# A graph layer with a residual norm: the diagonal as an input, and overflow maxima taken once

## The edit

The host lays the adjacency's diagonal out as an array of its own, 128 rows of 32 numbers, and the kernel loads that in place of single elements of the adjacency. The arrays `rest`, `valid` and `ends` hold all 32 tiles; the maxima that each batch took over them (`ovr`, `ovk`, `ove`) are gone, and the three reductions at the end read the whole arrays. `rest` and `valid` become bf16. Two buffers of the slow path move from `junk` into `G`.

```diff
-    [[], ["p0"], ["r1", "mn"], ["p1", "sm"], ["r2", "d0", "p2", "d1"], ["r3", "lt"], ["ovr", "v16", "v32"], ["rank"], ["code", "ovk"], []],
-    [[], ["offc", "end"], ["ge"], ["ove", "R"], [], [], ["einf", "s1"], ["hit"], ["hk"], ["red", "sh", "i0"]],
+    [[], ["p0"], ["r1", "mn"], ["p1", "sm"], ["r2", "d0", "p2", "d1"], ["r3", "lt"], ["v16", "v32"], ["rank"], ["code"], []],
+    [[], ["offc", "end"], ["ge"], ["R"], [], [], ["einf", "s1"], ["hit"], ["hk"], ["red", "sh", "i0"]],
...
-        rest = sb("rest", [P, NT, KW])
+        rest = sb("rest", [P, T, KW], BF16)
...
-        valid = sb("valid", [P, NT, KEYS])
+        valid = sb("valid", [P, T, KEYS], BF16)
...
-        end4 = sb("end4", [P, NT])
+        ends = sb("ends", [P, T])
...
-            act.dma_start(adj_d[:], bass.AP(tensor=adj.tensor, offset=0, ap=[[T * (N + 1), P], [N + 1, T]]),
-                          allow_slow_non_contiguous=True).then_inc(diag_loaded, 16)
+            act.dma_start(adj_d[:], adj_own).then_inc(diag_loaded, 16)
...
-                if op == "ovr":
-                    after("r3")
-                    done(dve.tensor_tensor(ov_r[:, 0:nb, :], ov_r[:, 0:nb, :], rest[:, 0:nb, :], ALU.max))
...
-                if op == "ovk":
-                    done(dve.tensor_tensor(ov_k[:, 0:nb, :], ov_k[:, 0:nb, :], own[:, :, I_KEY + 7:I_KEY + KW:8], ALU.max))
...
-                if op == "ove":
-                    done(dve.tensor_tensor(ov_e[:, 0:nb], ov_e[:, 0:nb], end4[:, 0:nb], ALU.max))
...
-            dve.tensor_reduce(flag_f[:, 0:1], ov_k[:], AX.XY, ALU.max)
-            dve.tensor_reduce(flag_f[:, 3:4], ov_r[:], AX.XY, ALU.max)
-            dve.tensor_reduce(flag_f[:, 1:2], ov_e[:], AX.X, ALU.max).then_inc(flag_s, 1)
+
+            dve.tensor_reduce(flag_f[:, 0:1], valid[:, :, 7:KW:8], AX.XY, ALU.max)
+            dve.tensor_reduce(flag_f[:, 3:4], rest[:], AX.XY, ALU.max)
+            dve.tensor_reduce(flag_f[:, 1:2], ends[:], AX.X, ALU.max).then_inc(flag_s, 1)
...
+        "adj_own": _np.diagonal(adj).reshape(P, n // P),
```

More of the change, by code:

```diff
@@ L62, in wait, with gnn_layer @@
         eng.wait_ge(s, v)
-def gnn_layer(nc, x, turned_x, adj, turned_w, out):
+def gnn_layer(nc, x, turned_x, adj, adj_own, turned_w, out):
     N, D = x.shape
@@ L157, in gnn_layer @@
         J = sb("J", [P, T, CH], I32)
-        ov_r = sb("ov_r", [P, NT, KW])
-        ov_k = sb("ov_k", [P, NT, 2])
-        ov_e = sb("ov_e", [P, NT])
         einf = sb("einf", [P, T, 4])
         G = sb("G", [P, GR, CH, ROW])
-        junk = sb("junk", [P, 4, D])
+        junk = sb("junk", [P, 2, D])
         junk_a = sb("junk_a", [P, 2, D], BF16)
@@ L252, in gnn_layer @@
         sm = sb("sm", [P, 4])
-        u_d = [junk[:, k, :] for k in range(2)]
-        y_d, x_d = [junk[:, 2 + k, :] for k in range(2)]
+        u_d = [G[:, 0, k, 0:D] for k in range(2)]
+        y_d, x_d = [G[:, 1, k, 0:D] for k in range(2)]
         turn_ps, nrow_ps = pack_ps
@@ L657, in _ @@
             last.then_inc(bits_done, 1)
-            dve.memset(ov_r[:], 0.0)
-            dve.memset(ov_k[:], 0.0)
-            dve.memset(ov_e[:], 0.0)
             def kept(t):
@@ L743, in lists @@
                     after("p2")
-                    without(2, rest[:, 0:nb, :])
+                    without(2, rest[:, t0:t1, :])
                 if op == "lt":
@@ L748, in lists @@
                     done(dve.tensor_tensor(below[:, 0:nb, :], level(0), second, ALU.is_lt))
-                if op == "ovr":
-                    after("r3")
-                    done(dve.tensor_tensor(ov_r[:, 0:nb, :], ov_r[:, 0:nb, :], rest[:, 0:nb, :], ALU.max))
                 if op == "v16":
                     after("lt")
-                    done(dve.scalar_tensor_tensor(out=valid[:, 0:nb, 0:KW], in0=level(0), scalar=LO, in1=below[:, 0:nb, :],
+                    done(dve.scalar_tensor_tensor(out=valid[:, t0:t1, 0:KW], in0=level(0), scalar=LO, in1=below[:, 0:nb, :],
                                                   op0=ALU.is_ge, op1=ALU.mult))
                 if op == "v32":
-                    done(dve.tensor_scalar(valid[:, 0:nb, KW:KEYS], own[:, :, I_KEY + KW:I_KEY + KEYS], LO, None, ALU.is_ge))
-                if op == "ovk":
-                    done(dve.tensor_tensor(ov_k[:, 0:nb, :], ov_k[:, 0:nb, :], own[:, :, I_KEY + 7:I_KEY + KW:8], ALU.max))
+                    done(dve.tensor_scalar(valid[:, t0:t1, KW:KEYS], own[:, :, I_KEY + KW:I_KEY + KEYS], LO, None, ALU.is_ge))
                 if op == "rank":
@@ L764, in lists @@
                                                 keep[:, 0:nb, :].rearrange("p j k -> p (j k)"),
-                                                valid[:, 0:nb, :].rearrange("p j k -> p (j k)"), 0.0, ALU.mult, ALU.add))
+                                                valid[:, t0:t1, :].rearrange("p j k -> p (j k)"), 0.0, ALU.mult, ALU.add))
                 if op == "code":
                     after("rank")
-                    done(dve.tensor_tensor(own[:, :, I_CODE:I_CODE + KEYS], rank[:, 0:nb, :], valid[:, 0:nb, :], ALU.mult))
+                    done(dve.tensor_tensor(own[:, :, I_CODE:I_CODE + KEYS], rank[:, 0:nb, :], valid[:, t0:t1, :], ALU.mult))
                 if op == "offc":
@@ L772, in lists @@
                 if op == "end":
-                    done(dve.tensor_tensor(end4[:, 0:nb], off_ps[:, 0:nb], rank[:, 0:nb, KEYS - 1], ALU.add))
+                    done(dve.tensor_tensor(ends[:, t0:t1], off_ps[:, 0:nb], rank[:, 0:nb, KEYS - 1], ALU.add))
                 if op == "ge":
@@ L776, in lists @@
                     e = edge_no[:].rearrange("p (o e) -> p o e", o=1).to_broadcast([P, nb, P])
-                    f = end4[:, 0:nb].rearrange("p (j o) -> p j o", o=1).to_broadcast([P, nb, P])
+                    f = ends[:, t0:t1].rearrange("p (j o) -> p j o", o=1).to_broadcast([P, nb, P])
                     done(dve.tensor_tensor(GE[:, 0:nb, :], e, f, ALU.is_ge))
-                if op == "ove":
-                    done(dve.tensor_tensor(ov_e[:, 0:nb], ov_e[:, 0:nb], end4[:, 0:nb], ALU.max))
                 if op == "R":
@@ L953, in _ @@
                 slot(s)
-            dve.tensor_reduce(flag_f[:, 0:1], ov_k[:], AX.XY, ALU.max)
-            dve.tensor_reduce(flag_f[:, 3:4], ov_r[:], AX.XY, ALU.max)
-            dve.tensor_reduce(flag_f[:, 1:2], ov_e[:], AX.X, ALU.max).then_inc(flag_s, 1)
+            dve.tensor_reduce(flag_f[:, 0:1], valid[:, :, 7:KW:8], AX.XY, ALU.max)
+            dve.tensor_reduce(flag_f[:, 3:4], rest[:], AX.XY, ALU.max)
+            dve.tensor_reduce(flag_f[:, 1:2], ends[:], AX.X, ALU.max).then_inc(flag_s, 1)
             dve.wait_ge(flag_s, 1)
-            dve.tensor_scalar(flag_f[:, 0:1], flag_f[:, 0:1], flag_f[:, 3:4], LO, ALU.max, ALU.is_ge).then_inc(flag_s, 1)
+            dve.tensor_scalar(flag_f[:, 0:1], flag_f[:, 3:4], LO, flag_f[:, 0:1], ALU.is_ge, ALU.max).then_inc(flag_s, 1)
             dve.wait_ge(flag_s, 2)
@@ L1019, in _ @@
                     tile(t)
-_INS = ["x", "turned_x", "adj", "turned_w"]
+_INS = ["x", "turned_x", "adj", "adj_own", "turned_w"]
 def kernel(**inputs):
@@ L1033 @@
     x, w = _np.asarray(inputs["x"]), _np.asarray(inputs["L0_gnn_W"])
+    adj = _np.asarray(inputs["adj"])
     (n, d), k = x.shape, x.shape[1] // P
@@ L1037 @@
         "turned_x": x.reshape(P, n // P, k, P).transpose(3, 1, 2, 0).reshape(P, n // P, d),
-        "adj": _np.asarray(inputs["adj"]),
+        "adj": adj,
+        "adj_own": _np.diagonal(adj).reshape(P, n // P),
         "turned_w": w.T.reshape(k, P, d).transpose(1, 0, 2),
```

## What the kernel has to compute

```python
Wh = x @ W.T                                    # x: 4096 x 256, W: 256 x 256
norms = jnp.linalg.norm(Wh, axis=1, keepdims=True)
sim = Wh @ Wh.T / (norms * norms.T + 1e-8)
mask = (adj > 0) | jnp.eye(4096, dtype=bool)    # adj: 4096 x 4096 int32, ones with probability 0.000488
alpha = softmax(where(mask, sim, -inf), axis=1)
h = x + alpha @ Wh
out = (h - mean(h)) / sqrt(var(h) + 1e-5)       # over the last axis
```

## The kernel as it stood

| what | before |
|---|---|
| median of 3 runs | 267.1 us (264.9 to 267.68) |
| the profiled execution's own time | 267.37 us |
| span of the profile | 265.6 us |
| TensorE busy | 192.5 us (72%) |
| VectorE busy | 182.4 us (69%) |
| ScalarE busy | 176.3 us (66%) |
| GpSimd busy | 133.0 us (50%) |
| moved by DMA | 88.94 MB |

### Its profile

How to read it: one execution, slowest core, us unless ns; L and a number is a source line. 1 busy time by engine, 2 the same in 40 slices (tenths; PEclk the granted TensorE clock), 3 DMA queues, 4 the chain that set the end, 5 groups by cost and what they waited for, 6 DMA issues and landing times.

```text
span 265.6 us, 4422 instructions
## 1 busy us (share of the span) xinstructions
PE 192.5 (72%) x1140; PEld 157.1 (59%) x1140; DVE 182.4 (69%) x879; ACT 176.3 (66%) x359; POOL 133.0 (50%) x159
## 2 busy tenths in 40 slices
PE   0999993005677578779967997996886868689960
PEld 0888882004476367558856875774665757567740
DVE  5345443002763885789589789978997999979961
ACT  1367987400549629585886999698597778437782
POOL 7810001000007747883885688878277547777200
PEclk9999999555679979999999999999999999979997
DMA  7999999994979999999999999999999963334322
GB/s 249 415 433 395 438 413 424 435 324 163 380 289 386 425 405 402 418 411 395 381 416 405 386 408 423 409 411 415 416 422 412 408 227 89 109 91 120 89 76 83
DMA packets 19259, 88.94 MB, mean 335 GB/s; under 512 B 7283, under 2 KB 11523, under 8 KB 14112
## 3 DMA queue, kind: packets, MB, share of 16 engines
q1 hardware_dynamic: 9936, 75.76, 70.1%
q0 software_dynamic: 5184, 12.86, 13.9%
q10 hardware_dynamic: 4112, 0.02, 0.9%
HBM read 84.26 MB, written 8.42 MB: 349 GB/s over the span
## 4 chain that ended last, share of the span: by engine, by line
DMA 31%; issue 19%; DVE 17%; PE 14%; POOL 12%; ACT 4%; POOLq 0%; SPq 0%; DVEq 0%
DMA adjb<-in_adj 16%; DMA G<-wh_rows,J 13%; POOL G L412 10%; PE out_ps L428 6%; PE pack_ps L482 3%; DVE junk L832 3%; ACT mask L565 2%; POOL Oc L403 2%; DMA X<-in_turned_x 2%; DVE X L872 2%; PE out_ps L459 1%; DVE info L693 1%; PE info_bank L446 1%; DVE mask L822 1%; DVE st L876 1%
## 5 line engine op out<-in xcount | busy, mean ns | idle before, releaser
L412 POOL DMA_INDIRECT G<-wh_rows,J x96 | 104.5, 1089 | 29.6 <-issue 28.2
L565 ACT ACTIVATE mask<-adjb,neg_half 128x1536 bf16<-128x1536 int32 x64 | 97.3, 1564 | 10.8 <-DMA adjb<-in_adj 10.7
L482 PE MATMUL pack_ps<-mask,bit_w 128*128 128x256 bf16 x512 | 65.7, 285 | 38.5 <-issue 21.7
L482 PEld LDWEIGHTS pack_ps<-mask,bit_w 128*128 128x128 bf16 x512 | 50.6, 102 | 52.8 <-ACT mask L565 22.6
L428 PE MATMUL out_ps<-WT,X 128*128 128x256 f32 x128 | 29.7, 395 | 6.7 <-DMA X<-in_turned_x 6.7
L832 DVE CUSTOM_DVE_ANT_0 junk<-G,Wh 128x256 f32<-128x256 f32 x64 | 25.6, 418 | 12.2 <-DMA G<-wh_rows,J 12.1
L459 PE MATMUL out_ps<-G,dg 128*128 128x257 f32 x128 | 33.5, 385 | 0.0
L428 PEld LDWEIGHTS out_ps<-WT,X 128*128 128x128 f32 x128 | 24.9, 199 | 10.8 <-issue 6.6
L693 DVE MAX8 info<-pack_ps 128x8 f32<-128x128 f32 x64 | 15.7, 288 | 17.3 <-PE pack_ps L484 17.3
L459 PEld LDWEIGHTS out_ps<-G,dg 128*128 128x128 f32 x128 | 24.5, 192 | 3.5
L392 POOL COPY info<-Wh 128x4 f32<-128x4 f32 (+1 forms) x9 | 1.6, 186 | 47.5 <-DVE J L815 47.5
(11 more groups left out here) (108 smaller groups left out, 299.3 us busy)
## 6 DMA issues: line engine op xcount, KB each, us to landing
adjb<-in_adj SPq DMA_DIRECT2D x32, 2048.0 KB, 13.5
wh_rows<-Wh POOLq DMA_DIRECT2D x4, 1032.0 KB, 12.7
X<-in_turned_x SPq DMA_DIRECT2D x4, 1024.0 KB, 9.0
out<-X SPq DMA_DIRECT2D x32, 128.0 KB
G<-wh_rows,J POOLq DMA_INDIRECT x96, 7.4
WT<-in_turned_w SPq DMA_DIRECT2D x1, 256.0 KB, 2.7
adj_d<-in_adj ACTq DMA_DIRECT2D x1, 16.0 KB, 60.1
```

The costliest lines, as they stand in the source:

```text
L412: pool.indirect_dma_start(out=G[:, g, c, :], out_offset=None, in_=wh_rows, in_offset=bass.IndirectOffsetOnAxis(ap=J[:, t, c:c + 1].bitcast ...
L482: pe.matmul(pack_ps[t % 2][:, 0:WORDS], bit_w[:, q, :], mask[:, t % 2, q * WORDS:q * WORDS + WORDS], start=q == 0, stop=False)
L565: part = act.activation(mask[:, t % 2, lo:lo + QA // 2], adjb[:, t % NA, lo:lo + QA // 2], ACT.Sign, bias=neg_half[:, 0:1])
```

## A guess before measuring

From about 80 us until the last adjacency tile lands, transfers at some 415 GB/s were taken to bound the kernel. Gains of 7 us for the diagonal and some 0.5 us for the maxima gave 259.5 us, range 256 to 264.

## On the chip

The kernel now needs 2.8% less time.

The changed kernel takes 259.35 us (median of 4 runs, 258.81 to 260.12), the kernel before 267.39 us beside it. The ratio is 0.9719, with a 95% interval of 0.9652 to 0.9786: 8.0 us, or 2.8%, faster. The span of the profile fell from 265.6 to 257.6 us.

A forecast was written before the change was run, and what follows sets the result against it.

The forecast's parts named there:

- 7 us forecast for the diagonal: Transfers lost from 42 to 80 us: 2.4 + 5.4 us, plus 2.4 us for small pieces, 10 at most, counted as 7.
- Holes that were to remain: Start-up and the first gathers were to keep some transfer holes, so 7 us were counted of at most 10.
- a bound of 10 us: Most the diagonal could bring: 2.4 us and 5.4 us of lost transfers in 42 to 80 us, 2.4 us for pieces.
- The wait should go altogether: VectorE's 18.8 us wait for the diagonal ahead of the self weights was to vanish with rows of 128 bytes.
- The pieces' own price: The diagonal's four-byte pieces were put at 0.9% of the DMA engines' span, 2.4 us.
- The batch maxima: At most 5.9 us of VectorE, mostly under transfers; dropping those of the last batches was to gain some 0.5 us.
- The reductions at the end: Made longer by the change, estimated at 0.6 us more, and expected to hide under the last stores.
- The rival, VectorE giving the lead back: VectorE, at 18 of 20 us, becomes the limit; lead lost before the last tile, leaving 266 us; 0.10 for within 1%.

## Review

### Why the prediction was right, and where a step of it missed

**Main cause.** The kernel became faster because VectorE no longer stands still for the adjacency's diagonal ahead of its fourth compare. In the kernel before it waited there for 18.8 us, its part of the compare lay behind the wait, buffers of the adjacency came free late, and from 42 to 80 us the transfers fell to 364 and 298 GB/s, where the changed kernel holds 429 and 422. With the diagonal as an input of its own and nothing else changed, the kernel took 258.97 us against 266.99 before, the whole gain. With that load put late again, but as plain rows, it took 266.63 against 267.84: the wait alone, without one small piece, takes nearly all of it back. The loss goes on after the wait has ended: from 61 to 80 us, with VectorE at work again, the kernel before moved 298 GB/s. TensorE, which had worked 1.17 us in the 19 us ahead of that, had a mean granted clock of 0.64 there (0.50, the lower of its two levels, from 59 to 67 us), against 0.93 in the changed kernel. How much of the loss in that stretch is due to the slower restart, no run shows.

**The size: 7 us forecast for the diagonal, some 7.5 in all, 8.0 measured.** The prediction didn't count the 18.8 us of the wait, but the transfers lost under and after it, since from 80 us on the DMA engines are full. That was the right account. By 80 us the changed kernel had moved 3760 KB more (411 against 364 GB/s), or 9.1 us at its later rate. Its last adjacency tile landed 9.3 us earlier, and its last compare on VectorE started 7.9 us earlier.

**Holes that were to remain: missed.** From a bound of 10 us the prediction took 3 off, for holes that the start-up and the first gathers would keep. In the two stretches concerned none remained: from 42 to 80 us the DMA share was 1.01 and 1.02, and the rates of 429 and 422 GB/s even lie above the 416 that it reckoned with. The hole gave back (429 - 364) x 19 + (422 - 298) x 19 = 3591 KB, 8.6 us at 416 GB/s, where the prediction had 2.4 + 5.4 = 7.8 us. That the forecast came out close all the same is in part luck: it took 3 us off for holes that were not there, while 1.3 us were lost on VectorE, for which its sum took nothing off.

**The wait should go altogether: missed in part.** The wait for the diagonal went, yet 4.7 us of the 18.8 remain, since ScalarE's exponential for the same weights comes late too. The profile of before names only the last releaser, and this one, at 46.5 us, lay hidden under it. It opens no hole: the DMA engines are full in that stretch.

**The pieces' own price: 2.4 us forecast, 1.8 us measured, not resolved by the times alone.** With the pieces fetched in addition, and nobody waiting for them, the kernel took 261.14 us, 1.8 more than without; the intervals of the two (0.9706 to 0.9819 and 0.9652 to 0.9786) overlap. The rates point the same way: over the first 80 us that run moved 405 GB/s against 411 without the pieces, 480 KB less, or 1.2 us at 413 GB/s.

**The batch maxima: 0.5 us forecast, not seen.** Without the maxima but with the old load the kernel took 266.77 us, ratio 0.9983 (0.9945 to 1.0021). Half a microsecond lies within that, so the term is neither shown nor refuted. The maxima took 2.0 + 1.5 + 1.3 = 4.8 us of VectorE, and those of six of the nine batches lay between 80 and 213 us, under full transfers.

**The reductions at the end.** They were to add 0.6 us and hide under the last stores. They take 1.1 us where the short ones took 0.155 + 0.210 + 0.147 = 0.5 us. From VectorE's last operation ahead of them (it starts at 250.61 us) to the end of the span are 7.0 us, and 6.9 us in the run with the diagonal alone, which has the short ones (from 250.42 to 257.3). So they did hide.

**The rival, VectorE giving the lead back,** holds for a small part. VectorE's 18 of 20 us, from which it was argued, hold only from 160 us on; from 80 to 160 us it worked 60.2 of 80 us in the kernel before. The lead of 9.3 us at the landing of the last tile shrank to 7.9 us at VectorE's last compare. From that landing (211.9 us) to the compare (214.7 us) VectorE was at other work without a gap, so the missing 1.3 us went there, as far as one profile of each kernel shows.

### What to carry to other kernels

When an engine waits for a small transfer on a path that feeds a stream, don't price the wait by its length: look for the bytes that the stream fails to move under it and after it, and divide by the rate that it holds when full. A transfer of many small pieces beside a full stream had no landing time of its own here; it landed when the stream let it, so to move its consumer a few slots later may only move the hole. Where the data can be laid out as rows by whoever prepares the inputs, and issued ahead of the stream, the question does not arise; what the host spends on that is not in this metric.

### What the runs showed of the hardware

The same 4096 pieces of four bytes landed 60.1 us after their issue where VectorE began to wait for them at 42 us, so that the stream ran dry some 12 us later, 93.4 us where it began to wait at 77 us, and 150.9 us where nothing waited for them. All were issued within the first 2 us. The last figure is 150.9 / 257 = 0.59 us for each of the 4112 / 16 = 257 packets that one DMA engine had to move on average. A 16 KB row of the adjacency takes an engine 0.63 us at a sixteenth of 415 GB/s (an estimate from the rates in the windows). That fits one piece for each row of the stream. The packet records of the traces, counted by queue, bear it out. With nothing waiting for the pieces, 709 of them started from 61 to 88 us, beside 708 packets of the queue that carries the adjacency. In the kernel before, 264 started from 42 to 54 us beside 271 of that queue, and then, with that queue running dry, 1764 beside 127 from 54 to 61 us. The Trainium skill, "DMA: Bandwidth & Descriptors", section "Queues, rings and completion order", says that each DMA engine goes round the queues it has work for and changes only at the end of a packet; by that rule a queue of tiny packets moves no faster than one packet per turn of the large ones, and the landing times and the counts agree.
